# Convolution block on 8 cores: two tap products summed by DMA before the accumulator, and an earlier order behind them

## What was changed

The two tap products of a tile are added to each other by one DMA (`add_pair`), and a second DMA adds the sum to the accumulator (`add_taps`). A product's buffer now comes free with other transfers. In windows 2 to 7 VectorE's list is reordered: the product of tile 2 behind four taps of tile 1, the low part of g2 within its own window, the product of tile 0 first in the next strip, the low part of g1 two operations further. ScalarE does the GELU of tile 0 in the last part of its own strip, and the high part of g1 in the first part of the next. The out products go into listed slots (slot = 5 x part + pair). The first windows and window 8 have their lists changed likewise.

```diff
-PRODUCT_LATER = {0: 1, **{w: 4 for w in range(2, NW - 3)}, NW - 3: 5}
-OUT_FROM = {1: 0, 2: 3, 3: 7}
+PRODUCT_LATER = {0: 1, **{w: 0 for w in range(1, NW - 3)}, NW - 3: 5}
+OUT_SLOTS = {1: (5, 6, 7, 8, 9, 10, 11, 12, 12, 13, 13, 14),
+             NW - 3: (3, 4, 8, 8, 13, 13, 13, 13, 18, 18, 18, 18),
+             NW - 2: (8, 13, 13, 18, 18, 18), NW - 1: (8, 13, 13, 18, 18, 18), NW: (13, 18, 18)}
+OUT_SLOTS.update({S: (3, 5, 6, 7, 8, 10, 11, 12, 13, 15, 15, 16) for S in range(2, NW - 3)})
...
-DMA_TAPS = (((0, 1), (0, -1)), (), ((0, 1), (0, -1)))
+DMA_TAPS = {2: ((0, 1), (0, -1)), 0: ((0, 1), (0, -1))}
+DMA_WINDOWS = range(2, NW - 3)
+SUM_IN = {2: 0, 0: 1}
 TMPS = 2
+LATE = range(1, NW - 3)
...
-            def add_tap(w, n):
...
-                if i:
-                    pool.wait_ge(tap_in[k], (dma_taps_before(k, w) + i) * 16)
-                else:
-                    pool.wait_ge(tap[k], taps_before(k, w + 1))
...
-                pool.dma_start(dw_ops(w, k)[1][i][0], tmp_rows(w, use), accum_op=ALU.add).then_inc(tap_in[k], 16)
+            def add_pair(w, k):
...
+                pool.wait_ge(tmp_ready, products_made(w, k, 1))
+                fence()
+                pool.dma_start(tmp_of(w, k, 0), tmp_of(w, k, 1), accum_op=ALU.add).then_inc(pair_in[k], 16)
+            def add_taps(w, k):
...
+                pool.wait_ge(tap[k], taps_before(k, w + 1))
+                pool.wait_ge(pair_in[k], dma_before(w + 1) * 16)
+                fence()
+                pool.dma_start(acc[:, k, *area(w)], tmp_of(w, k, 0), accum_op=ALU.add).then_inc(tap_in[k], 16)
             for S in range(NW + 1):
-                add_tap(S, 0)
-                add_tap(S, 1)
+                add_pair(S, 2)
+                add_taps(S, 2)
                 add_x(S - 1, 0)
-                add_tap(S, 2)
-                add_tap(S, 3)
+                add_pair(S, 0)
+                add_taps(S, 0)
                 add_x(S - 1, 1)
                 add_x(S - 1, 2)
...
-                if h == 0 and use >= TMPS:
-                    w_was, k_was, i_was = PRODUCTS[use - TMPS]
-                    act.wait_ge(tap_in[k_was], (dma_taps_before(k_was, w_was) + i_was + 1) * 16)
+                if h == 0:
+                    if (k, i) == (2, 0):
...
+                        wait(act, pair_in[0], dma_before(w) * 16)
+                    elif k == 2:
+                        wait(act, tap_in[0], dma_before(w) * 16)
+                    else:
+                        act.wait_ge((pair_in if i == 0 else tap_in)[2], dma_before(w + 1) * 16)
...
                 else:
                     between = (
-                        (m[0], before[:1], before[1:], m[1][:1], []),
-                        (l1[:1], l1[1:], c0, m[1][1:], []),
-                        (c1, m[2], m[3][:1], m[3][1:], []),
-                        (g2nd[:1], g2nd[1:], h0 + h1, h2, l2),
+                        (m[0], l1, m[1][:1], m[1][1:], []),
+                        (c0, [], m[2][:1], m[2][1:], []),
+                        (m[3], c1, g2nd[:1], g2nd[1:], []),
+                        (h0 + h1, h2, l2, g0[:1], g0[1:]),
                     )
...
                 if 2 <= w < NW - 2:
-                    return c + a + b[:-2], b[-2:], [lambda: product(2), lambda: product(0)]
+                    return c + a + b[:4], b[4:], [lambda: product(2), lambda: product(0)]
...
                 elif w:
-                    ops[0:0] = rests[:1]
-                    if w == 1 or w - 1 not in PRODUCT_LATER:
-                        ops[4:4] = rests[1:]
-                    else:
-                        ops[5:5] = rests[1:]
+                    ops[2:2] = rests[1:]
+                if w in LATE:
+                    ops[-2:-2] = [lambda w=w: rest_of_g(w, 2)]
```

More of the change, by code:

```diff
@@ L132, in chunks, with out_products @@
     return [(max(r, r0), min(r + per, r0 + nr)) for r in range(r0 // per * per, r0 + nr, per)]
-def out_products(w, p):
+def out_products(w, p, i):
     if not 0 <= w < NW:
@@ L139, in out_products, with products_before @@
     every = [(m, n) for m in range(KT) for n in range(len(chunks(w)))]
[L140 to L148, removed]
+    slots = OUT_SLOTS[w + 1]
+    if len(every) != len(slots):
+        slots = [slots[j * len(slots) // len(every)] for j in range(len(every))]
+    return [job for job, slot in zip(every, slots) if slot == p * MOST + i]
+def products_before(w):
+    return sum(KT * len(chunks(v)) for v in range(w))
 def there_before(w):
@@ L169, in bank_jobs @@
     inverses += [("right", S)] if g < GROUPS_X and has_more(g) else []
-    outs = [("y", S - 1, m, c) for m, c in out_products(S - 1, p)]
     slots = [[] for _ in range(MOST)]
[L172 to L175, removed]
+    few = len(pairs_of(g + 1)) < NPAIR
     for i, name in enumerate(inverses):
-        slots[min(i, 2) if S else 1].append(name)
-    for i, name in enumerate(outs):
-        slots[max(0, last - (len(outs) - 1 - i))].append(name)
+        slots[1 if few or S == 0 else min(i, 2)].append(name)
+    for i in range(MOST):
+        slots[i] += [("y", S - 1, m, c) for m, c in out_products(S - 1, p, i)]
     return slots
@@ L197, in tensor_share @@
             work += sum(COLUMNS[job[0]] for job in bank_jobs(S, v)[n])
+        work += sum(COLUMNS[job[0]] for jobs in bank_jobs(S, v)[len(pairs):] for job in jobs)
         if (v, len(pairs)) == (p, i):
@@ L218, with dma_before, products_made @@
 USE = _bank_uses()
-DMA_TAPS = (((0, 1), (0, -1)), (), ((0, 1), (0, -1)))
+DMA_TAPS = {2: ((0, 1), (0, -1)), 0: ((0, 1), (0, -1))}
+DMA_WINDOWS = range(2, NW - 3)
+SUM_IN = {2: 0, 0: 1}
 TMPS = 2
+LATE = range(1, NW - 3)
 def dma_taps(tile, w):
[L228 to L241, removed]
+    return DMA_TAPS.get(tile, ()) if w in DMA_WINDOWS else ()
+def dma_before(w):
+    return sum(v < w for v in DMA_WINDOWS)
+def products_made(w, tile, i):
+    return 4 * dma_before(w) + list(DMA_TAPS).index(tile) * 2 + i + 1
 def vector_first(w):
@@ L345, in conv_kernel @@
         tap_in = [sem(f"tap_in{k}") for k in range(KT)]
+        pair_in = [sem(f"pair_in{k}") for k in range(KT)]
         pool_step = sem("pool_step")
@@ L389, in tap_diag, with tmp_of @@
             return xt[:].rearrange("p u q c -> p (u q c)")[:, tap * P:(tap + 1) * P]
-        def tmp_rows(w, use):
-            return tmp[:, use % TMPS, area(w)[0]]
+        def tmp_of(w, k, i):
+            return tmp[:, SUM_IN[k] if i == 0 else 1 - SUM_IN[k], area(w)[0]]
         def gelu2(w):
@@ L544, in add_x, with fence @@
                                ).then_inc(res_in[m] if w < NW - 3 else late_res_in[m], 16)
-            def add_tap(w, n):
-                if w >= NW or n >= len(dma_order(w)):
-                    return
-                k, i = dma_order(w)[n]
-                if i:
-                    pool.wait_ge(tap_in[k], (dma_taps_before(k, w) + i) * 16)
-                else:
-                    pool.wait_ge(tap[k], taps_before(k, w + 1))
[L558 to L561, removed]
-                pool.dma_start(dw_ops(w, k)[1][i][0], tmp_rows(w, use), accum_op=ALU.add).then_inc(tap_in[k], 16)
+            fences = [0]
+            def fence():
+                fences[0] += 1
+                pool.wait_ge(pool_step, fences[0])
+                nc.gpsimd.tensor_tensor(pool_s[:, 1:2], pool_s[:, 0:1], pool_s[:, 0:1], ALU.add).then_inc(pool_step, 1)
+            def add_pair(w, k):
+                if not dma_taps(k, w):
+                    return
+                pool.wait_ge(tmp_ready, products_made(w, k, 1))
+                fence()
+                pool.dma_start(tmp_of(w, k, 0), tmp_of(w, k, 1), accum_op=ALU.add).then_inc(pair_in[k], 16)
+            def add_taps(w, k):
+                if not dma_taps(k, w):
+                    return
+                pool.wait_ge(tap[k], taps_before(k, w + 1))
+                pool.wait_ge(pair_in[k], dma_before(w + 1) * 16)
+                fence()
+                pool.dma_start(acc[:, k, *area(w)], tmp_of(w, k, 0), accum_op=ALU.add).then_inc(tap_in[k], 16)
             for S in range(NW + 1):
-                add_tap(S, 0)
-                add_tap(S, 1)
+                add_pair(S, 2)
+                add_taps(S, 2)
                 add_x(S - 1, 0)
-                add_tap(S, 2)
-                add_tap(S, 3)
+                add_pair(S, 0)
+                add_taps(S, 0)
                 add_x(S - 1, 1)
@@ L863, in center, with product @@
                     ins.then_inc(center_ready[k], 1)
-            def product(w, n, h):
-                if n >= len(dma_order(w)):
+            def product(w, k, i, h):
+                if not dma_taps(k, w):
                     return
[L869 to L873, removed]
-                if h == 0 and use >= TMPS:
-                    w_was, k_was, i_was = PRODUCTS[use - TMPS]
-                    act.wait_ge(tap_in[k_was], (dma_taps_before(k_was, w_was) + i_was + 1) * 16)
+                if h == 0:
+                    if (k, i) == (2, 0):
+                        act.wait_ge(emptied, t_there(w))
```

(28 more changed lines are left out.)

## What the kernel has to compute

```python
def reference(x, L0_conv_fft_filter, L0_conv_w_in, L0_conv_w_dw, L0_conv_w_out):   # x: (2, 384, 256, 256) f32
    return x + conv(_gn(x), ...)            # _gn: group norm, 32 groups

def conv(x, fft_filter, w_in, w_dw, w_out):
    t = einsum('bchw,oc->bohw', x, w_in)                        # 384 -> 384
    tp = t.reshape(b, hid, hb, 8, wb, 8)                        # 8x8 patches
    tf = rfft2(tp, axes=(3, 5)) * fft_filter                    # per channel
    t = irfft2(tf, s=(8, 8), axes=(3, 5)).reshape(b, hid, h, w)
    t = conv_general_dilated(t, w_dw, (1, 1), 'SAME', feature_group_count=hid)   # 3x3, depthwise
    x1, x2 = t[:, :192], t[:, 192:]
    g = gelu(x1, approximate=False) * x2
    return einsum('bchw,oc->bohw', g, w_out)                    # 192 -> 384
```

## Baseline

| | before |
|---|---|
| time, median of 3 | 975.22 us (973.85 to 981.52) |
| profiled execution: its time / span of its slowest core | 978.91 us / 977.1 us |
| busy in the span: TensorE / VectorE / ScalarE / GpSimd | 624.9 / 795.7 / 418.2 / 69.3 us |
| 1 MB transfers acc<-tmp | 24, 8.3 us from issue to landing (median) |
| 1 MB transfers y<-in_x_own (adds x) | 18, 12.9 us |
| tap instruction on VectorE, 128x2048 | 2.34 us |
| product on ScalarE, 128x1024 (half a tile) | 1156 ns, 48 of them |

### One profiled run, no edit

How to read it: one execution, slowest core, us unless ns; L and a number is a source line. 1 busy time by engine, 2 the same in 40 slices (tenths; PEclk the granted TensorE clock), 3 DMA queues, 4 the chain that set the end, 5 groups by cost and what they waited for, 6 DMA issues and landing times. The chain is left out here.

```text
span 977.1 us, 10242 instructions; the slowest of 8 cores (966.2 to 977.1 us)
## 1 busy us (share of the span) xinstructions
PE 624.9 (64%) x3796; PEld 578.0 (59%) x3796; DVE 795.7 (81%) x846; ACT 418.2 (43%) x723; POOL 69.3 (7%) x83
## 2 busy tenths in 40 slices
PE   0000000000010699899979989999989999999997
PEld 0000000000010699899979889889889889898555
DVE  3778887788778437788979879999979899898887
ACT  0000000000010155657758658767767677766343
POOL 0000000000000000001031020021120020110011
PEclk9999999999999999999989999999999999999898
DMA  8999999999999122138599589599598499498087
GB/s 256 338 338 337 340 338 341 337 335 333 340 337 309 45 65 66 50 74 103 128 190 149 114 211 227 135 232 215 143 225 216 120 226 216 121 205 246 0 230 230
DMA packets 61493, 206.68 MB, mean 212 GB/s; under 512 B 27828, under 2 KB 29956, under 8 KB 41732
## 3 DMA queue, kind: packets, MB, share of 16 engines
q1 hardware_dynamic: 43348, 157.46, 48.3%
q0 software_dynamic: 18096, 48.57, 27.8%
HBM read 155.68 MB, written 25.17 MB: 185 GB/s over the span
## 5 line engine op out<-in xcount | busy, mean ns | idle before, releaser
L1120 DVE SCALAR_TENSOR_TENSOR acc<-t_buf,taps,acc 128x2048 f32<-128x2048 f32 (+4 forms) x224 | 387.5, 1736 | 3.6 <-ACT acc L861 0.5
L605 PE MATMUL ps<-dft_s,xt 128*128 128x128 f32 x870 | 129.3, 287 | 270.1 <-DMA xt<-in_x_px 256.1
L1046 DVE BATCH_NORM_STATS2 y<-t_buf 128x6 f32<-128x512 f32 x384 | 236.6, 681 | 63.2 <-DMA t_buf<-in_x_all 63.0
L605 PEld LDWEIGHTS ps<-dft_s,xt 128*128 128x128 f32 x870 | 122.2, 202 | 279.6 <-DMA xt<-in_x_px 257.3
L761 ACT ACTIVATE bx_hi<-ps 128x384 fp32r<-128x384 f32 x145 | 72.0, 497 | 283.1 <-PE ps L605 280.0
L633 PE MATMUL ps<-wi_hi,bx_hi 128*128 128x384 f32 x435 | 162.4, 373 | 3.3 <-DVE tf L1099 1.5
L634 PE MATMUL ps<-wi_lo,bx_hi 128*128 128x384 f32 x435 | 149.3, 343 | 0.0
L635 PE MATMUL ps<-wi_hi,bx_lo 128*128 128x384 f32 x435 | 149.1, 343 | 0.0
L1099 DVE TENSOR_TENSOR tf<-ps,fil 128x384 f32<-128x384 f32 x145 | 80.3, 554 | 77.2 <-PE ps L635 76.1
L668 PE MATMUL ps<-dftt_s,tf 128*128 128x128 f32 (+1 forms) x816 | 106.5, 275 | 1.0 <-DVE tf L1099 1.0
L668 PEld LDWEIGHTS ps<-dftt_s,tf 128*128 128x128 f32 x816 | 104.4, 192 | 1.7 <-DVE tf L1099 1.7
(11 more groups left out here) (72 smaller groups left out, 595.6 us busy)
## 6 DMA issues: line engine op xcount, KB each, us to landing
t_buf<-in_x_all SPq DMA_DIRECT2D x94, 1024.0 KB, 16.3
xt<-in_x_px SPq DMA_DIRECT2D x72, 384.0 KB, 4.0
acc<-tmp POOLq DMA_DIRECT2D x24, 1024.0 KB, 8.3
y<-in_x_own POOLq DMA_DIRECT2D x18, 1024.0 KB, 12.9
out<-y SPq DMA_DIRECT2D x18, 1024.0 KB, 7.2
t_buf<-in_x_all SPq DMA_DIRECT2D x8, 256.0 KB, 14.9
y<-in_x_own POOLq DMA_DIRECT2D x3, 600.0 KB, 11.6
out<-y SPq DMA_DIRECT2D x3, 600.0 KB, 5.9
```

The source lines that it names most:

```text
L605: mm = nc.tensor.matmul(dft_bank(n)[:, k * P:(k + 1) * P], xt[:, u % XRING, q, k * P:(k + 1) * P], dft_s[:], start=(k == 0), stop=(k == KT ...
L1046: ins = nc.vector.bn_stats(bnst[:, at:at + 6], ring[:, n % RING, i * BN:(i + 1) * BN])
L1120: nc.vector.scalar_tensor_tensor(dst, src, weight, dst, ALU.mult, ALU.add).then_inc(tap[k], 1)
```

## A guess before measuring

The prediction had TensorE set the pace where the change acts, its own gaps limiting the gain. It took 12 us won in five windows, 14 in six, against 3 us of new waits: 975 - 14 + 3 gives 964 us, range 951 to 980.

## Timing with the edit

The kernel now needs 2.9% less time.

The changed kernel takes 947.88 us (median) against 975.0 us for the kernel before in the same series: ratio 0.9711, 95% interval 0.9683 to 0.9739, so 28 us less (975 x 0.0289). One of the four executions of the changed kernel took 1013.18 us, with one die at a granted clock of 0.89 to 0.92; the median counts it, the ratio does not. The profiled execution took 948.57 us, its slowest core 946.8 us. That is under the forecast range.

A forecast was written before the change was run, and what follows sets the result against it.

The forecast's parts named there:

- the mechanism of the pair sum: In a tile's tap products: the pair is summed during VectorE's work, so the last product waits for one transfer behind the taps.
- 9 us of pauses behind ScalarE: TensorE before the forward products, behind ScalarE's low part, 480 to 850 us: 9 of 12.7 us taken as won.
- the price of a pause: TensorE's gaps from 480 to 850 us, 12.7 and 9.2 us: no more than these gaps can be won.
- of the 9.2 us only 3 are won: TensorE before the first out product: out products begin earlier but still soon after the low part of g.
- some 3 us of new waits: GELU of tile 0 waits within its own window for two chained transfers of 8.3 us each; some 3 us lost.
- the wait of the last product: ScalarE's 6.21 us wait in the window shown goes; the 2.37 us wait becomes some 3 us, mostly hidden.
- VectorE, at nine tenths, leaves no room for much more: VectorE's load was said to leave little room for gain beyond the forecast 964 us.
- The rival in which transfers queue behind the x additions: Chained transfers queue, GELU comes late, TensorE stands 3 us longer in each of six windows: 993 us; slower had chance 0.12.

## Afterwards

### Why the prediction was half right

The forecast was faster, 964 us, with a range of 951 to 980; 947.88 us were measured. The direction and the mechanism of the pair sum held, the sum was less than half of the gain: 11 us forecast, 28 us (by the ratio) measured. The terms can be set side by side for five strips, compared on the slowest core of each kernel. Forecast: 9 us of pauses behind ScalarE, 3 us of pauses behind the low part of g, nothing for the clock, 2.5 us of new waits against them; 9.5 us won. Measured: 7.9, 9.2 and 9.0 us, with 2.0 us of idle time left; 24.1 us won.

- The main cause is that the one add behind the taps no longer has a second transfer in front of it. Before, a strip was set by a loop: the taps of tile 2 on VectorE, two transfers of 8 us in a row, ScalarE's last product, TensorE behind it. The new chain with the second product written a part earlier, and nothing else, gives ratio 0.9799, some 20 of the 28 us. The chain without that early product gives 0.9968: the pair's sum then starts no sooner than the taps end. Shares of this kind do not add up, however: with the chain and the early product both in place, a single operation of VectorE moved one tap later took some 24 of the 28 us back (below). The forecast said that "the pair is summed while VectorE still works"; this was right, but it comes from the order of ScalarE's list and not from the chain by itself. That the two adds could not simply be issued together fits the Trainium skill (DMA: Bandwidth & Descriptors, section Rules for kernel authors), by which an accumulating transfer must wait for the semaphore of an earlier one on the same bytes; in the trace before, the second add is issued 8.2 us behind the first. No run here issued them together.
- The step that failed first is the price of a pause. The forecast took TensorE's recorded pauses (12.7 and 9.2 us from 480 to 850 us) as the most that could be won, and so put the clock at nothing. But behind a pause the clock often fell to half, and the matmuls of five strips went from 343.1 to 334.1 us of busy time: 9 us that no row of waits shows (on the slowest core; 3.6 to 11.7 us core by core). The granted clock of 0.97 stood beside the 1.00 in the two stretches that the forecast itself quoted. When the low part of g was made one tap later in the changed kernel, a 2.7 us pause came back in each strip, and five strips lost 12.4 us of idle time and 8.9 us of clock.
- The term "of the 9.2 us only 3 are won" was mis-sized. All 9.2 us went: with the product of tile 0 first in the strip, the low part of g ends before its first out product, and no wait of TensorE behind it is left. It was a matter of one operation: with the low part one tap later the kernel is back at ratio 0.9971.
- The term "some 3 us of new waits" came near the 2.0 us that are left, but not by its reason. The GELU of tile 0, where the forecast had them, shows no wait for its transfers in the five strips. What is left of TensorE's idle time is 1.2 us behind ScalarE and 0.8 us behind VectorE. ScalarE itself waits for a transfer once in each strip, 17.4 us in five, so 3.5 us in the mean where the forecast had some 3; but it is the wait of the last product that stayed, which the forecast had as gone, and the earlier one that went.
- "VectorE, at nine tenths, leaves no room for much more" did not bound the gain: VectorE's 324 us of work in five strips fit into 336.1 us as they had into 360.2.
- The bound was put in the wrong place as well. The forecast had TensorE set the pace before. Filling the pause behind the low part of g with work, which kept the clock from falling there, gave ratio 0.9996, while taking one of the two transfers out of the loop gave 0.9799: the loop over the transfers set the strip. TensorE comes close to setting the pace alone only after the change: 334.1 of 336.1 us busy.
- The rival in which transfers queue behind the x additions did not come up: in the changed kernel those transfers took 13.1 us (12.9 before), the pair sums 9.1 us and the adds to the accumulator 8.9 us (8.3 before), and GELU was not late.
- Order and chain are one change: the new order with the old chain is slower than before, ratio 1.0215, with ScalarE waiting 69.2 us for transfers in five strips.

Open: how the last 6 to 9 us (from 953.95 to 947.88 us, or by the ratios, which come from two series, 0.9799 to 0.9711) divide between the earlier product, the earlier GELU and the spread of the out products was not tried apart; the pauses of 9.8 us in five strips that they remove are of that size. Nor did a run show what clock alone is worth: filling the pause behind the low part of g took away the falls behind it, but gained nothing that could be measured, neither in the kernel before nor in the one with the new chain and the early product (0.9789 against 0.9799).

### What to carry to other kernels

When a transfer must follow a computation and another one comes behind it, look for what can be added before the computation ends, and then check that its inputs are written early enough; a shorter chain whose first link starts late was worth 3 us here, and some 20 with the first link early. When TensorE is close to being the bound, price a pause by its length plus the busy time that its matmuls gain where no pause stands in front of them: compare strips with the same matmuls. And before pricing a wait at all, ask which loop it lies on, since a pause taken away beside another wait of the same strip can come back there whole.

### What the runs showed of the hardware

On the slowest core of the kernel before, TensorE's granted clock fell to 0.50 behind two of four pauses of 1.78 to 1.79 us, and behind one of 2.03 and two of some 2.9 us; the fall that was cut finely lost 1.7 us. With the low part of g one tap later it fell in four of five strips, each with a pause of 2.7 us. A transfer that adds one 1 MB tile of SBUF to another took 8.0 to 9.1 us from issue to landing (the medians of these kernels) in either form, `tmp<-tmp` or `acc<-tmp`.
